# Expert token lists of 40-byte records with gathered rows, in parts of ten and six token tiles

### Which function is being tuned?

```python
# layer 0: adaptive layer norm, local attention + MLP, then a mixture of experts
h = layernorm(x) * (1 + ca) + sa           # sa..gb: silu(c) @ wmod
x = x + ga * attn_block(h)                 # qkv, 16 heads, window 128 with neighbours, proj, MLP 4096
h = layernorm(x) * (1 + cb) + sb
logits = norm(h) @ norm(centroids).T + h @ w_route.T     # 8 experts
gates = softmax(logits where among the top 2, else -inf)
y = gelu(einsum('bsd,edh->bseh', h, w1) + b1)            # 1024 -> 512
o = einsum('bseh,ehd->bsed', y, w2) + b2                 # 512 -> 1024
x = x + gb * einsum('bse,bsed->bsd', gates, o)
```

### What was edited?

The row lists become lists of records of ten 32-bit words: the row to read, the output row, and eight gates. Routing scatters the record alone; the token row stays in `s_h2`, which was written already. The expert stage loads all records of a part at once and gathers each tile's rows from `s_h2` by an indirect transfer on GpSimd's queue. The fills of the row lists go; the spare records are copied without a wait at the start of attention. The parts are ten and six token tiles with 384 and 256 rows per expert, so an item has three or two full row tiles (before four, or one and a half). The first load of modulation weights stands ahead of the first weight casts on its queue.

```diff
-NT_A = 12
-CAP_A = 512
-CAP_B = 192
+NT_A = 10
+CAP_A = 384
+CAP_B = 256
 FAR = 1e6
-NT_ALL = NT_OWN + 4
-ROWW = D // 2 + 9
+NT_ALL = NT_OWN + CAP_A // 128
+LW = 10
...
+    ent_in = din("ent_in", [128, 16 * LW], U32)
+    spare_a = din("spare_a", [NEXP * CAP_A, LW], U32)
+    spare_b = din("spare_b", [NEXP * CAP_B, LW], U32)
...
-    s_h2 = scr("s_h2", [NT_OWN, TOK, D], BF16)
-    s_xs = [scr("s_xsa", [NEXP * CAP_A, ROWW], U32),
-            scr("s_xsb", [NEXP * CAP_B + 64, ROWW], U32)]
+    s_h2 = scr("s_h2", [NT_OWN * TOK, D], BF16)
+    s_l = [scr("s_la", [NEXP * CAP_A, LW], U32),
+           scr("s_lb", [NEXP * CAP_B, LW], U32)]
...
+    T_mq, T_mld, T_mrow = {}, {}, {}
+    wq4 = v3(wmod_q, 8)
+
+    def load_mod(i):
+        T_mld[i] = move("gpsimd", wq4, wmod_s[:, :, 2048 + 256 * i:2304 + 256 * i],
+                        dsem["wq"], T_mq.get(i - 1))
+
+    load_mod(0)
     for i in range(4):
...
-    load_mod(0)
     T_lnb2 = run("vector", lambda e: e.tensor_copy(lnb2_bf[:, :], lnfm2[:, 8:16]),
                  T_ln2)
-    T_z = run("vector", lambda e: e.memset(A.again(zrow, F32)[:, :], 0.0))
-    T_zero = []
-
-    def fill(i):
-
-        if i < 6:
-            x = s_xs[0] if i < 4 else s_xs[1]
-            n, np_ = (8, 128) if i < 4 else (25, 32)
-            k = i if i < 4 else i - 4
-            x = x[k * n * np_:(k + 1) * n * np_, :].rearrange(
-                "(p n) c -> p n c", n=n)
-            zr = zrow[0:np_, :]
-            src = bass.AP(zr.tensor, zr.offset,
-                          [[zr.ap[0][0], np_], [0, n], [1, ROWW]])
-        else:
-            k = i - 6
-            x = y_out[(NT_OWN + 2 * k) * 128:(NT_OWN + 2 * k + 2) * 128, :]
-            x = x.rearrange("(p n) (a c) -> p (n a) c", n=2, a=2)
-            zr = A.again(zrow, F32)
-            src = bass.AP(zr.tensor, zr.offset,
-                          [[zr.ap[0][0], 128], [0, 4], [1, D // 2]])
-        T_zero.append(move("scalar", x, src, dsem["z"], T_z))
-        if i == 7:
-
-            for h in range(2):
-                move("scalar", s_xs[h][:, D // 2:ROWW], (spare_a, spare_b)[h][:, :],
-                     dsem["z"], T_zero[-1])
+    T_z = run("vector", lambda e: e.memset(zrow[:, :], 0.0))
+
+
+
+    for h in range(2):
+        move("scalar", s_l[h][:, :], (spare_a, spare_b)[h][:, :], dsem["z"])
+
+    def fill(k):
+
+        x = y_out[ts(NT_OWN + k, 128), :].rearrange("p (a c) -> p a c", a=2)
+        src = bass.AP(zrow.tensor, zrow.offset,
+                      [[zrow.ap[0][0], 128], [0, 2], [1, D // 2]])
+        move("scalar", x, src, dsem["z"], T_z)
...
-        if p % 8 == 2 and p // 8 < 8:
-            fill(p // 8)
+        if p in (104, 106, 108):
+            fill((p - 104) // 2)
...
-                tail[:, 1:9], ga[:, 0:8], 0.5, 0.5, ALU.mult, ALU.add),
-                tk["th"], *T_sc2.get(t - 2, ()))
-            tk["g2"] = run("vector", lambda e: e.tensor_copy(
-                tail[:, 0:1], tid[:, t:t + 1]), T_ti)
+                ent32[:, t * LW + 2:(t + 1) * LW], ga[:, 0:8], 0.5, 0.5, ALU.mult,
+                ALU.add), tk["th"], T_ti)
             T_sc2[t] = []
             for j in range(2):
-                need("gpsimd", T_idx[t], T_h2[t], tk["g2"])
+                need("gpsimd", T_idx[t], tk["g1"])
                 sem = msem[f"g{2 * (t % 2) + j}"]
                 E.op("gpsimd", lambda e, j=j: e.indirect_dma_start(
-                    s_xs[h][:, :], bass.IndirectOffsetOnAxis(
+                    s_l[h][:, :], bass.IndirectOffsetOnAxis(
                         ap=idx_all[:, 2 * t + j:2 * t + j + 1], axis=0),
-                    h2u[t % 2][:, :], None, bounds_check=bound[h],
+                    ent[:, ts(t, LW)], None, bounds_check=bound[h],
                     oob_is_err=False), inc=sem.bump(16))
...
-    xsu = [A.alloc(f"xs{i}", [128, ROWW], U32) for i in range(8)]
-    xs = [A.again(x, BF16)[:, 0:D] for x in xsu]
-    xtail = [A.again(x, F32)[:, D // 2:ROWW] for x in xsu]
+    xs = [A.alloc(f"xs{i}", [128, D], BF16) for i in range(8)]
...
+    NTL, W = (3, 2), 128
     ITEMS = [(h, e) for h in range(2) for e in range(NEXP)]
-    TILES = []
-    for i, (h, e) in enumerate(ITEMS):
-        for j in range(-(-CAP[h] // 128)):
-            TILES.append((i, j, e * CAP[h] + j * 128))
+    TILES = [(i, j) for i, (h, e) in enumerate(ITEMS) for j in range(NTL[h])]
     first = {}
-    for n, (i, j, r0) in enumerate(TILES):
+    for n, (i, j) in enumerate(TILES):
         first.setdefault(i, n)
-    T_xsl, T_xt, T_xe, T_f1, T_g, T_f2, T_fv, T_add, T_gate, T_place = (
-        {}, {}, {}, {}, {}, {}, {}, {}, {}, {})
+    T_xsl, T_xt, T_xe, T_f1, T_g, T_f2, T_fv, T_add = (
+        {}, {}, {}, {}, {}, {}, {}, {})
+    T_l = [move("scalar", v3(lst[h], 8),
+                s_l[h].rearrange("(e p j) c -> p e (j c)", e=8, j=NTL[h]),
+                esem[("la", "lb")[h]]) for h in range(2)]
+
+    def entry(n):
+
+        i, j = TILES[n]
+        h, ex = ITEMS[i]
+        return h, ex, (ex * NTL[h] + j) * LW, W
 
     def load_xs(n):
-        i, j, r0 = TILES[n]
-        T_xsl[n] = move("scalar", xsu[n % 8][:, :], s_xs[ITEMS[i][0]][r0:r0 + 128, :],
-                        esem[f"xs{n % 8}"], T_xt.get(n - 8), T_gate.get(n - 8),
-                        T_place.get(n - 8))
-
-    for n in range(8):
+        h, ex, c, w = entry(n)
+        need("gpsimd", T_l[h], T_xt.get(n - 8))
+        sem = esem[f"xs{n % 8}"]
+        E.op("gpsimd", lambda e: e.indirect_dma_start(
+            xs[n % 8][0:w, :], None, s_h2[:, :], bass.IndirectOffsetOnAxis(
+                ap=lst[h][0:w, c:c + 1], axis=0),
+            bounds_check=bound[3], oob_is_err=True), inc=sem.bump(16))
+        T_xsl[n] = (sem, sem.n)
+
+    for n in range(3):
         load_xs(n)
     T_b1 = move("gpsimd", b1fm[:, :], b1_fm_in[:, :], esem["b1"])
     T_gb = move("gpsimd", rs(0), wide(3), esem["gb"])
+    for n in range(3, 8):
...
     def turn(n):
 
-        i, j, r0 = TILES[n]
-        T_xt[n] = transposes(bb(n % 2), xs[n % 8], 8, T_xsl[n], T_xe.get(n - 2))
+        i, j = TILES[n]
+        h, ex, c, w = entry(n)
+        b = bb(n % 2)
+        for k in range(8):
+            fn = (lambda e, k=k: e.transpose(
+                b[:, k * w:(k + 1) * w], xs[n % 8][0:w, ts(k, 128)],
+                ident_bf[0:w, 0:w]))
+            if k < 7:
+                quiet("tensor", fn, T_xsl[n], T_xe.get(n - 2), T_id)
+        T_xt[n] = run("tensor", fn)
         T_xe[n] = run("scalar", lambda e: e.activation(
-            xT3[:, :, ts(j, 128)], v3(bb(n % 2), 8), AF.Copy), T_xt[n],
+            xT3[:, :, ts(j, w)], v3(b[:, 0:8 * w], 8), AF.Copy), T_xt[n],
             T_f1.get((i - 1, 3)))
-        ex, s = ITEMS[i][1], n % 16
-        T_gate[n] = run("vector", lambda e: e.tensor_copy(
-            gate[:, s:s + 1], xtail[n % 8][:, 1 + ex:2 + ex]), T_xsl[n],
-            T_fv.get(n - 16))
-        T_place[n] = run("gpsimd", lambda e: e.tensor_copy(
-            place[:, s:s + 1], xtail[n % 8][:, 0:1]), T_xsl[n], T_add.get(n - 16))
         if n + 8 < len(TILES):
             load_xs(n + 8)
 
     def first_mm(i, m):
         h, ex = ITEMS[i]
-        w = CAP[h]
-        nt = -(-w // 128)
+        w, nt = CAP[h], NTL[h]
         u = 4 * i + m
         T_f1[(i, m)] = mms(bf(2 + u % 2)[:, 0:w],
                            [(w13[:, ex * 8 + k, ts(m, 128)], xT3[:, k, 0:w])
@@ -1425,30 +1426,29 @@
             T_f2.get(first[i] - 1))
 
     def second_mm(n):
-        i, j, r0 = TILES[n]
-        h, ex = ITEMS[i]
-        w = min(128, CAP[h] - j * 128)
+        i, j = TILES[n]
+        h, ex, c, w = entry(n)
         b = 4 + 2 * (n % 2)
-        s = n % 16
+        cg = c + 2 + ex
         for nn in range(2):
             T_f2[n] = mms(bf(b + nn)[0:w, :],
-                          [(hT3[:, m, j * 128:j * 128 + w],
+                          [(hT3[:, m, ts(j, w)],
                             w23[:, ex * 4 + m, ts(nn, 512)]) for m in range(4)]
                           + [(sel_bf[0:8, ex * 128:ex * 128 + w],
                               b2_bf[0:8, ts(nn, 512)])],
                           T_fv.get(n - 2), T_g[4 * i + 3], T_e2[ex], T_sel)
             T_fv[n] = run("vector", lambda e, nn=nn: e.scalar_tensor_tensor(
                 yo[n % 5][0:w, ts(nn, 512)], bf(b + nn)[0:w, :],
-                gate[0:w, s:s + 1], rs(0)[0:w, ts(nn, 512)], ALU.mult, ALU.mult),
-                T_f2[n], T_add.get(n - 5), T_gate[n], T_gb)
+                lst32[h][0:w, cg:cg + 1], rs(0)[0:w, ts(nn, 512)], ALU.mult,
+                ALU.mult), T_f2[n], T_add.get(n - 5), T_l[h], T_gb)
 
 
         before = [T_add[k] for k in nxt.get(i - 1, ())]
-        need("gpsimd", T_fv[n], T_place[n], *before)
+        need("gpsimd", T_fv[n], *before)
         sem = esem[f"yo{n % 5}"]
         E.op("gpsimd", lambda e: e.indirect_dma_start(
             y_out[:, :], bass.IndirectOffsetOnAxis(
-                ap=place[0:w, s:s + 1], axis=0),
+                ap=lst[h][0:w, c + 1:c + 2], axis=0),
```

(53 more changed lines are left out.)

### What does the profiler show before the change?

How to read it: one execution, slowest core, us unless ns; L and a number is a source line. 1 busy time by engine, 2 the same in 40 slices (tenths; PEclk the granted TensorE clock), 3 DMA queues, 4 the chain that set the end, 5 groups by cost and what they waited for, 6 DMA issues and landing times.

```text
span 1480.7 us, 24909 instructions; the slowest of 8 cores (1459.6 to 1480.7 us)
## 1 busy us (share of the span) xinstructions
PE 1197.2 (81%) x8877; PEld 695.1 (47%) x8877; DVE 686.2 (46%) x1355; ACT 490.3 (33%) x1106; POOL 264.4 (18%) x364
## 2 busy tenths in 40 slices
PE   2278698988497877879999989898999208999995
PEld 0134344444255544456666656665666103334452
DVE  1665377866456656642435535252542501332332
ACT  0124255554355553322232222222223003233241
POOL 3222110001000000010121213122112202323432
PEclk9579899999799987579999999999999658999998
DMA  9999859999866548969537556473322896777865
GB/s 168 187 173 146 178 120 162 173 172 165 87 92 124 117 99 184 232 185 251 152 82 185 107 136 168 89 174 78 135 81 79 258 307 175 149 154 158 147 112 86
DMA packets 103552, 223.12 MB, mean 151 GB/s; under 512 B 13328, under 2 KB 46256, under 8 KB 99328
## 3 DMA queue, kind: packets, MB, share of 16 engines
q0 software_dynamic: 56240, 86.70, 38.8%
q1 hardware_dynamic: 27264, 107.72, 23.3%
q10 hardware_dynamic: 19920, 27.03, 9.9%
HBM read 192.64 MB, written 117.10 MB: 209 GB/s over the span
## 4 chain that ended last, share of the span: by engine, by line
PE 56%; DMA 21%; DVE 8%; issue 5%; ACT 4%; POOL 2%; ACTq 1%; SPq 1%; another core or an unknown queue 0%; POOLq 0%; DVEq 0%
PE bank L242 24%; PE pair L242 14%; PE bank L1096 10%; DMA y<-arena 7%; DMA arena<-wmod 5%; PE bank L250 3%; DMA arena<-s_x 3%; DMA arena<-s_w 3%; ACT arena L589 2%; DMA arena<-s_xsa 2%; DVE arena L585 1%; PE pair L561 1%; ACTq L235 1%; PE pair L250 1%; PE bank L611 1%
## 5 line engine op out<-in xcount | busy, mean ns | idle before, releaser
L242 PE MATMUL bank<-arena 128*128 128x512 bf16 (+5 forms) x1776 | 385.2, 360 | 50.2 <-ACT arena L639 25.8
L242 PE MATMUL pair<-arena 128*128 128x256 bf16 (+2 forms) x2560 | 352.2, 284 | 6.0 <-SPq L205 4.3
L242 PEld LDWEIGHTS pair<-arena 128*128 128x128 bf16 x2560 | 243.2, 99 | 107.4 <-issue 17.8
L1096 PE MATMUL bank<-arena 128*128 128x512 bf16 x1024 | 267.0, 381 | 6.0 <-DVE arena L1115 3.1
L242 PEld LDWEIGHTS bank<-arena 128*128 128x128 bf16 (+1 forms) x1776 | 147.0, 101 | 228.6 <-issue 116.6
L1086 ACT ACTIVATE arena<-pair,fc1b_fm 128x256 bf16<-128x256 f32 x256 | 121.3, 474 | 349.8 <-PE pair L242 346.4
L589 ACT ACTIVATE arena<-pair,arena 128x384 bf16<-128x384 f32 x256 | 146.5, 578 | 172.0 <-DVE arena L585 147.0
L250 PE MATMUL bank<-ident_bf,arena 128*128 128x128 bf16 x1056 | 95.0, 238 | 68.3 <-ACT arena L589 18.2
L1440 DVE SCALAR_TENSOR_TENSOR arena<-bank,arena,repl 128x512 f32<-128x512 f32 (+1 forms) x96 | 71.9, 749 | 160.9 <-PE bank L242 160.9
L1096 PEld LDWEIGHTS bank<-arena 128*128 128x128 bf16 x1024 | 100.6, 98 | 78.1 <-issue 13.4
L585 DVE TENSOR_REDUCE arena<-pair 128x2 f32<-128x768 f32 x128 | 121.7, 951 | 6.5 <-PE pair L573 3.3
(11 more groups left out here) (143 smaller groups left out, 1037.5 us busy)
## 6 DMA issues: line engine op xcount, KB each, us to landing
arena<-s_w SPq DMA_DIRECT2D x32, 1024.0 KB, 23.5
arena<-x_ext SPq DMA_DIRECT2D x34, 512.0 KB, 8.2
s_w<-w_in POOLq DMA_DIRECT2D x16, 1024.0 KB, 13.6
s_xsa<-arena ACTq DMA_DIRECT2D x4, 2084.0 KB, 22.7
arena<-s_xsa ACTq DMA_DIRECT2D x32, 260.5 KB, 3.7
s_w<-wfc1T POOLq DMA_DIRECT2D x8, 1024.0 KB, 16.5
s_w<-wfc2T POOLq DMA_DIRECT2D x8, 1024.0 KB, 27.4
s_h<-arena SPq DMA_DIRECT2D x16, 512.0 KB, 12.6
```

The costliest lines, as they stand in the source:

```text
L242: fn = (lambda e, l=l, r=r, i=i: e.matmul(out, l, r, start=(i == 0), stop=(i == n - 1)))
L1096: T_2[mu] = run("tensor", lambda e, lt=lt, n=n, b=b: e.matmul(bf(b)[:, :], tT[mu % 4][:, ts(lt, 128)], wf2[:, m, ts(n, 512)], start=(m == ...
```

### How long did it take before?

| what | us |
|---|---|
| time, median of 3 runs | 1504.08 (1501.17 to 1560.67) |
| the profiled execution's own time | 1482.26 |
| its span on the slowest core | 1480.7 (cores 1459.6 to 1480.7) |
| TensorE busy | 1197.2 (81%) |
| VectorE busy | 686.2 (46%) |
| ScalarE busy | 490.3 (33%) |
| GpSimd busy | 264.4 (18%) |
| software queue q0, time of its packets as a share of 16 DMA engines' span | 38.8% |
| TensorE of the chain that ended last | 56% |
| DMA of the chain that ended last | 21% |

### Did it help?

Faster: a run takes 3.6% less time than it did.

The changed kernel took 1440.73 us (1438.41 to 1445.17, four runs) against 1502.62 us; the ratio is 0.964, with a 95% interval of 0.953 to 0.975. On another chip it was 0.968 (0.965 to 0.972), from 1437.75 and 1483.5 us. The time lies inside the predicted range, 12 us under the forecast. The profiled executions took 1482.26 and 1445.17 us, so this pair shows 37 us of the gain. Some executions of any of these kernels run several per cent longer, with a lower granted clock on the cores of one die; the ratios leave these out, and of the kernel with the new sizes alone a single execution remains.

A forecast was written before the change was run, and what follows sets the result against it. TensorE was taken to bound attention and part one of the experts, the chain of accumulating scatters part two. Savings of 25 + 37 less losses of 8 and 3 made 51 us off 1504: 1453 us, range 1425 to 1482.

The forecast's parts named there:

- Part one: Experts' first part: TensorE sets the pace, its work falls to three quarters, 20.7 to 16 us an item, saving about 37 us.
- Part two: Experts' second part: accumulating scatters, each waiting for the one before to land, set the pace; 9.8 to 10.8 us, 8 us lost.
- Attention: TensorE's waits of 17.0 us on a ScalarE copy and 11.4 us on modulation weights go; 25 of 28 us saved.
- The turn into the expert stage: Between routing and experts: a list load and then gathers replace a 23.2 us load of filled rows; 3 us lost.
- The rival: Experts: gathers sharing GpSimd's queue make each scatter take 15.7 us to land; near 1550 us, unlikely (slower by over 2%: 0.04).

### Why was the prediction right?

The main cause of the gain is the size of the parts: the expert stage has 40 row tiles instead of 48, and all eight that went were in part one, where TensorE sets the pace; part two kept 16 tiles, eight of them now full. The mean expert stage over the cores fell from 252.9 to 227.2 us. The kernel before with the new sizes and nothing else reached 223.5 us, and the changed kernel with the old sizes went back to 258.6 us. The second cause is two waits of TensorE in attention: with the early modulation load and the unwaited spare entries alone the time fell from 1481.4 to 1468.6 us, though the row fills were still written. Both together, without any list or gather, took 1442.0 us where the changed kernel took 1437.8 us and the one before 1483.5 us. Of the 42 us between the mean spans of the cores before and after, the stage makes 25.7 us, the stretch up to the last scatter of the routing 14.6 us and the turn between them 1.8 us. So the lists and the gathers by themselves bring 4 us, or nothing that can be told from none.

Point by point, on the profiled core:

- **Part one, forecast 37 us less by TensorE's work at three quarters: right.** It was 39.9 us. An item went from 20.6 to 15.3 us; the forecast had allowed for some stretching, to 16 us, and there was none.
- **Part two, forecast 8 us more because the chain of scatters, each waiting for the item before to land, sets the pace: the mechanism right, the size half.** It was 16.2 us. I had read 9.8 us an item from one repeat of the kernel before. Its mean over seven items is 9.3 us (from 1404.73 to 1469.81 us), and after the change it is 11.05 us (from 1351.37 to 1428.74 us), where I took 10.8. Seven steps of 1.75 us make 12 us. On the mean of the cores it is 9.1 and 10.8 us: the pace forecast for after was right, the one read for before too long. The other 4 us are the end, which I had not counted: from the last issue of a scatter to the end of the span it was 10.9 us and is 14.9 us. With the new sizes but no lists it was 11.8 us, so some three of the four come with the lists and gathers. They lie behind the transfers: the DMA engines fall idle about 8 us before the end of the changed kernel and about 5 us before that of a kernel with the new sizes but without lists. What happens there was not tried.
- **Attention, forecast 25 of 28 us saved (17.0 us of TensorE behind a copy on ScalarE, 11.4 us for the modulation weights): the waits went, but the term was too large, and it was that of the slowest core.** The last scatter of the routing came 12.1 us earlier on this core, 14.6 us on the mean of the cores. On the eight cores of the same execution of the kernel before, the longest wait for the copy was 7.5 to 18.2 us, 12.7 us on the mean, and only two cores waited for the weights: 16.0 us a core, not 28. The longest waits of core 0, for one, show no wait of a `bank` product for these weights at all, and for the copy (total us, times, longest us)

```profile
PE bank L242 <- ACT arena L639: 11.6, 8, 7.5
```

  All waits of TensorE from 80 to 480 us add up to 65.6 us a core before and 50.9 us after, 14.6 us less, so on the mean what was freed arrived. On this core half of it did not, and there the reason I gave, that TensorE is the busy engine after these waits, failed as a step. The first output tiles of the MLP came 22.4 us earlier on this core (18.6 us on the mean of the cores), the last ones 11.6 us (13.9 us). In between, VectorE's layer norm waited longer for the rows that come back from DRAM, and TensorE behind it. VectorE's waits in the MLP before (total us, times, longest us):

```profile
DVE stz L258 <- DMA arena<-s_x: 29.7, 8, 7.5
```

  and after:

```profile
DVE stz L258 <- DMA arena<-s_x: 40.4, 8, 8.5
```

  The 10.7 us between them are about what this core lost there. On the mean of the cores these waits rose by 4.7 us (26.2 to 30.9 us), and in the other profiled execution of the changed kernel not at all (25.8 us); there the last scatter came 21.1 us earlier than in the one trace of the kernel before. So the loss belongs to single cores and executions, and why the loads land later on this core (6.0 us in the median of this stretch after, 5.0 before) was not tried.

  The forecast named only half of what held ScalarE up. Before its copy at 401.3 us ScalarE waited 8.3 us until the last fill had landed, and then took 8.1 us to issue the two copies of spare entries behind it (start us, us; kernel before):

```profile
383.80 0.57 ACTq L235 DMA_DIRECT2D y<-arena  x1
...
393.22 0.60 ACTq L235 DMA_DIRECT2D s_xsa<-spare_a  x1
393.85 7.39 ACTq L235 DMA_DIRECT2D s_xsb<-spare_b  x1
401.34 1.02 ACT L639 ACTIVATE arena<-bank 128x1024 bf16<-128x1024 bf16 x1 [16.40 <-issue]
```

  The change takes both off this place, and so did the edits in attention alone.
- **The turn into the expert stage, forecast 3 us more: about none.** It was 1.1 us less: the records land sooner than the rows did, and a list load of 18.5 us and the gathers behind it take the place of a row load of 23.2 us.
- **The rival, gathers on GpSimd's queue that hold each scatter back to the longest landing, 15.7 us: did not come, and the figure was no scatter's.** That view of the transfers to the output has a landing time for the direct stores alone, and 15.7 us is that of one of the two fills of 1 MB. The landing of a scatter stands in the chain that ended last (start us, us, what). At the new sizes it is in the changed kernel

```profile
1418.23 7.94 DMA y<-arena
```

  and in the kernel with the new sizes and both edits in attention, but no list and no gather,

```profile
1406.47 8.55 DMA y<-arena
...
1417.66 8.26 DMA y<-arena
```

  Over the chains of all cores the medians are 7.95 and 8.2 us, and part two repeats after 10.8 us with and without gathers. Part one ran at TensorE's pace with three gathers and three scatters an item. The price that lists and gathers do have is 3 us of the mean stage at the new sizes: 226.8 us with them and 223.8 us without, and it lies in the end. At the old sizes the stage is 258.6 us with them and 252.9 us without, but part of this is a second tile of 96 rows in place of 64.

In the profiled pair attention gave 13 us less than forecast, part two took 8 us more, part one and the turn gave 7 us more: 37 us where the sum was 51. The times gave 62 us between the medians of the first measurement, whose runs of the kernel before start at 1485.71 us, and 46 us on a second chip. So the range held, and that the time came within 12 us of the forecast was in part luck: the sum was 14 us too high for the pair and 5 us for the second chip, and the 62 us of the first have to do with its time before, 1502.6 us against 1481.4 and 1483.5 us on two other chips, which no term of the sum covers.

### What carries over to other kernels?

Where a stage is split in parts with limits of their own, cost each part by its own limit: shrinking padding helped only where TensorE set the pace, and the part that hangs on a chain of scatters grew. Read the pace of such a chain from all its repeats and count its lag at the end as well. Two short waits that sit on an engine's own queue (a fill that ScalarE waits for, a load behind other loads) can be taken away without the redesign that happens to remove them. Price such waits on all cores and not on the slowest one alone: here they were 28 us on the profiled core and 16 us on the mean, and the mean of the cores gained 14.6 us. And see which transfers a landing time is taken from before it prices another kind.

### What did the runs show that was not expected?

- An accumulating scatter of 128 rows of 4 KB landed about 8 us after its issue in the chains of all cores (7.1 to 9.0 us), with the DMA engines idle between the items, and the kernel's end lay 14.9 us after the last issue.
- A copy of 1,600 rows of 36 bytes, issued right behind one of 4,096 such rows, held ScalarE's queue for 2.7 to 10.6 us on the eight cores of the kernel before, and SyncE's for 31.4 us in the kernel with the attention edits alone.
- Equal cores run the same stages in quite different times: in one execution of the changed kernel the last list scatter came between 1144.9 and 1175.1 us on the eight cores, at mean granted clocks of 0.894 to 0.921. The expert stage by itself took 222.4 to 230.8 us. A stage is better compared by its own length on all cores than by the span of the slowest.
